# Full-row attention matmuls with two separate energy and scan pairs, in place of half-row ones

## The edit

Every attention matmul takes all 128 array rows and adds to one bank for each channel tile, so the lower accumulators, their copy, and the join go. The bank pair that this frees lets every scan unit be 1,024 wide: one reduction and one exponential for each group. A group's first energy and scan matmul stand at its head, and the second ones between channel tile 0 and channel tile 1.

```diff
-        acc_t = [ps(f"acct_{c}", [128, QC]) for c in range(CT)]
-        accb = ps("accb", [128, CT * QC])
-        acc_b = [accb[:, c * QC:(c + 1) * QC] for c in range(CT)]
-        sc = [scw[:, k * 512:(k + 1) * 512] for k in range(2)]
-        wide = [scw, ee, accb]
+        acc = [ps(f"acc_{c}", [128, QC]) for c in range(CT)]
+        scv = ps("scv", [128, GW])
+        wide = [scv, scw, ee]
...
+        def bank_of(u):
+
+            return wide[u % 3] if u < UH else wide[1 - u % 2]
...
-            def attend(t, g, c, i, half):
+            def scan(u, k):
+                t, j, i = unit_at(u)
+                return pe.matmul(bank_of(u)[:, k * 512:(k + 1) * 512], U[t % 2][S0:S0 + KE, i * 128:(i + 1) * 128],
+                                 T[t // CH % 2][S0:S0 + KE, (j + k) * 512:(j + k + 1) * 512], start=True, stop=True)
+
+            def attend(t, g, c, i):
                 k, w, p = ((0, xh, Ph), (0, xl, Ph), (1, xh, Ph), (1, xl, Ph), (0, xh, Pl), (1, xh, Pl))[i]
                 s = (t * G + g) % RP
-                rows = slice(half * 64, (half + 1) * 64)
-                to = (acc_t, acc_b)[half][c]
-                return pe.matmul(to[:, :], w[rows, g * GM + k, c * 128:(c + 1) * 128], p[rows, s, k * QC:(k + 1) * QC],
+                return pe.matmul(acc[c][:, :], w[:, g * GM + k, c * 128:(c + 1) * 128], p[:, s, k * QC:(k + 1) * QC],
                                  start=g == 0 and i == 0, stop=g == G - 1 and i == 5)
+
+            def pair(e, u, k):
+                if 0 <= e < NG:
+                    mm = energy(e, k)
+                    if k == 1:
+                        mm.then_inc(e_done, 1)
+                if u < NG:
+                    mm = scan(u, k)
+                    if k == 1:
+                        mm.then_inc(s_done, 1)
...
-                if 0 <= e < NG:
-                    energy(e, 0)
-                if u < UH:
-                    scan_wide(u)
-                elif u < NG:
-                    scan(2 * u)
-                if 0 <= e < NG:
-                    energy(e, 1).then_inc(e_done, 1)
+                    if u >= UH + 1:
+                        pe.wait_ge(bsum_done, u - 1)
+                    elif u >= 3:
+                        pe.wait_ge(bsum_done, u - 2)
+                pair(e, u, 0)
...
                         for i in range(6):
                             if c == 0 and i == 4:
                                 pe.wait_ge(pl_done, n + 1)
-                            bot = attend(t, g, c, i, 1)
-                            top = attend(t, g, c, i, 0)
...
-                    if c == 0 and UH <= u < NG:
-                        scan(2 * u + 1)
+                            mm = attend(t, g, c, i)
...
+                    if c == 0:
+                        pair(e, u, 1)
...
-            def scale_top(t, c):
+            def scale(t, c):
                 dve.wait_ge(r_in, 16 * (t + 1))
...
-                nc.vector.tensor_tensor(tc[:, c, :], acc_t[c][:], R[:], ALU.mult).then_inc(top_done, 1)
-
-            def scale_bottom(t, c):
...
-            def join(t, c):
...
+                nc.vector.tensor_tensor(tb[:, c, :], acc[c][:], R[:], ALU.mult).then_inc(scaled, 1)
```

More of the change, by code:

```diff
@@ L31 @@
 GW = GM * QC
-SU = 2 * G
 LAG = 24
@@ L118, in attention @@
         xres = sb("xres", [128, 2, CT, QC], F32)
-        tc = sb("tc", [128, CT, QC], F32)
         R = sb("R", [128, QC], F32)
@@ L124, in attention @@
         rows_t = sb("rows_t", [128, 32], F32)
[L125 to L129, removed]
+        nb = sb("nb", [128, 2, G], F32)
+        bsum = sb("bsum", [128, 2, G], F32)
+        dd = sb("dd", [128, G], F32)
+        wg = sb("wg", [128, G], F32)
+        wd = sb("wd", [128, G], F32)
         negm = sb("negm", [128, QT], F32)
@@ L176, in attention @@
         r_in = sem("r_in")
-        top_done = sem("top_done")
-        bot_done = sem("bot_done")
         scaled = sem("scaled")
-        joined = sem("joined")
         e_done = sem("e_done")
@@ L196, in attention, with unit_at @@
         UH = LAG - 2
[L198 to L207, removed]
+        def unit_at(u):
+            t, w = divmod(u, G)
+            j, i = divmod(w, QT)
+            return t, 2 * j, i
+        def bank_of(u):
+            return wide[u % 3] if u < UH else wide[1 - u % 2]
         HEAD_F = {0: (0, 1, 2), 4: (3,)}
@@ L228, in part_groups @@
             if t == NT - 1:
-                return (1, 2, 3, 4, 5, 6)
+                return (4, 6)
             if t % CH == 0:
-                return (2, 5, 6, 11, 12, 13)
+                return (6, 13)
             if t % CH == CH - 1:
-                return (1, 2, 3, 6, 9, 12)
-            return (1, 3, 5, 11, 12, 13)
+                return (3, 12)
+            return (5, 13)
         def split_at(t, g):
@@ L297, in scan_rows @@
                 if t >= 2:
-                    sp.wait_ge(s_done, unit_count(SU * (t - 1) - 1))
+                    sp.wait_ge(s_done, G * (t - 1))
                     sp.wait_ge(ue_in[t % 2], 16 * (t // 2))
@@ L327, in load_r @@
                 if t >= 1:
-                    sp.wait_ge(top_done, CT * t)
                     sp.wait_ge(scaled, CT * t)
@@ L464, in _ @@
                         pe.wait_ge(fp_done, h - 1)
-                    project(h // 2, (h % 2 * 2, h % 2 * 2 + 1), acc_t[h % 2])
+                    project(h // 2, (h % 2 * 2, h % 2 * 2 + 1), acc[h % 2])
                 if 0 <= e < NG:
@@ L469, in _ @@
                     else:
-                        pe.wait_ge(bsum_done, (UH - 2) // 3 * 3 + 2)
+                        pe.wait_ge(bsum_done, UH - 1)
                     if e % (G * CH) == 0:
@@ L505, in _ @@
                         if g == 0 and t > 0:
-                            pe.wait_ge(top_done, CT * (t - 1) + c + 1)
-                            pe.wait_ge(bot_done, CT * (t - 1) + c + 1)
+                            pe.wait_ge(scaled, CT * (t - 1) + c + 1)
                         if n == 0 and c == 0:
                             pe.wait_ge(fp_done, 2 * FU)
-                            pe.wait_ge(bsum_done, (UH - 3) // 3 * 3 + 3)
                         for i in range(6):
@@ L513, in _ @@
                                 pe.wait_ge(pl_done, n + 1)
-                            bot = attend(t, g, c, i, 1)
-                            top = attend(t, g, c, i, 0)
[L516 to L521, removed]
-                    if c == 0 and UH <= u < NG:
-                        scan(2 * u + 1)
+                            mm = attend(t, g, c, i)
+                        if c == 0 and g == G - 1:
+                            mm.then_inc(acc_done, 1)
+                        if c == CT - 1:
+                            mm.then_inc(av_done, 1)
+                    if c == 0:
+                        pair(e, u, 1)
                     if c == 0 and projected(t, g) is not None:
@@ L529, in _ @@
             pe.wait_ge(p_done, NG)
-            pe.wait_ge(bsum_done, unit_count(SU * NT - 1))
+            pe.wait_ge(bsum_done, NG)
             pe.wait_ge(wk_done, 1)
@@ L550, in exps, with block_sum @@
                 else:
-                    act.wait_ge(av_done, 2 * (e - RP + 1))
+                    act.wait_ge(av_done, e - RP + 1)
                     nc.scalar.activation(Ph[:, e % RP, :], ee[:], ACT.Exp).then_inc(p_done, 1)
[L554 to L568, removed]
+            def block_sum(u):
+                t, g = divmod(u, G)
+                act.wait_ge(nmax_done, u + 1)
+                nc.scalar.activation(bank_of(u)[:], bank_of(u)[:], ACT.Exp, bias=nb[:, t % 2, g:g + 1],
+                                     accum_out=bsum[:, t % 2, g:g + 1]).then_inc(bsum_done, 1)
             def copy_f(s, h, bank):
@@ L590, in _ @@
                 for h in HEAD_F.get(u, ()):
-                    copy_f(h // 2, h % 2, acc_t[h % 2])
+                    copy_f(h // 2, h % 2, acc[h % 2])
                     if h == 1:
                         first_rows()
-                if g == 0 and t >= 1:
-                    copy_bottom(t - 1, 1)
                 if 0 <= e < NG:
                     exps(e)
[L598 to L605, removed]
+                if u < NG:
+                    block_sum(u)
                 if g == 8 and 0 <= t + 1 < NT:
@@ L615, in _ @@
                     act.wait_ge(xt_in[m % XB], 16 * (m // XB + 1))
-                    act.wait_ge(av_done, 2 * ((b * CH - 1) * G + k + 1))
+                    act.wait_ge(av_done, (b * CH - 1) * G + k + 1)
                     nc.scalar.copy(xh[:, 2 * k:2 * k + 2, :], landed[m % XB][:, 2 * p:2 * p + 2, :]).then_inc(xh_done, 1)
@@ L643, in split_f, with block_max @@
                                                Fp[s % 2][rows, :], ALU.mult, ALU.add).then_inc(hl_done, 1)
[L645 to L649, removed]
+            def block_max(u):
+                t, g = divmod(u, G)
+                dve.wait_ge(s_done, u + 1)
+                nc.vector.tensor_reduce(nb[:, t % 2, g:g + 1], bank_of(u)[:], AX.X, ALU.max,
```

(70 more changed lines are left out.)

## The computation

```python
# x: (4, 256, 64, 64); N = 4096 pixels; w1: (16, 256)
xf = x.reshape(B, C, N)
f = jnp.einsum('kc,bcn->bkn', w1, xf) + b1[None, :, None]
energy = jnp.einsum('bkn,bkm->bnm', f, f)
attention = jax.nn.softmax(energy, axis=-1)
out = jnp.einsum('bcm,bnm->bcn', xf, attention)
x = x + out.reshape(B, C, H, W) * 0.1
# then a binarised 3x3 convolution, batch normalisation over (0, 2, 3), and the residual
a, bw = sign(x), alpha * sign(w)
y = conv(a, bw)
return (y - mu) * rsqrt(var + 1e-5) * gamma + beta + x
```

## The kernel as it stood

| | before |
|---|---|
| median time | 1951.24 us (1951.19 to 1951.3, 2 runs) |
| the profiled execution: span | 1948.8 us |
| mean granted TensorE clock | 0.981 |
| TensorE matmul busy | 1885.5 us, 97%, 15,232 instructions |
| TensorE weight load busy | 1643.1 us, 84% |
| VectorE busy | 1710.8 us, 88% |
| ScalarE busy | 1416.6 us, 73% |
| GpSimd busy | 917.6 us, 47% |

### Profiler output for the unedited kernel

The page is one execution under the profiler, slowest core; times in us unless marked ns, Lnnn a source line. Parts: engine busy times, 40 slices in busy tenths (PEclk is TensorE's granted clock), DMA queues, the critical chain, the costliest instruction groups (busy, mean ns, idle before and its releaser), DMA issues. The chain is left out here.

```text
span 1948.8 us, 39991 instructions
## 1 busy us (share of the span) xinstructions
PE 1885.5 (97%) x15232; PEld 1643.1 (84%) x15232; DVE 1710.8 (88%) x2373; ACT 1416.6 (73%) x2787; POOL 917.6 (47%) x616
## 2 busy tenths in 40 slices
PE   6899999999999999999999999999999999999992
PEld 2799999999999989999999999999998898874440
DVE  7788888889998888999988888899989898858788
ACT  5777777778877777778777777788777777653335
POOL 5444444444444444444444444444444444259941
PEclk7899999999999999999999999999999999999996
DMA  7111211112211111022112110122111012235019
GB/s 224 32 43 59 63 32 44 32 65 65 67 50 57 56 41 41 31 73 93 58 50 70 32 38 22 39 78 65 32 32 31 32 33 79 100 117 228 1 42 389
DMA packets 57518, 133.37 MB, mean 68 GB/s; under 512 B 9840, under 2 KB 9840, under 8 KB 56432
## 3 DMA queue, kind: packets, MB, share of 16 engines
q1 hardware_dynamic: 57232, 130.71, 20.0%
q10 hardware_dynamic: 96, 0.10, 0.0%
HBM read 84.45 MB, written 33.62 MB: 61 GB/s over the span
## 5 line engine op out<-in xcount | busy, mean ns | idle before, releaser
L836 POOL CAST Ph<-P 128x1024 fp32r<-128x1024 f32 x496 | 733.7, 1479 | 893.9 <-ACT P L547 893.9
L558 ACT ACTIVATE scw<-scw,nb 128x512 f32<-128x512 f32 (+1 forms) x988 | 655.8, 664 | 310.9 <-DVE nb L649 310.5
L649 DVE TENSOR_REDUCE nb<-scw 128x1 f32<-128x512 f32 (+1 forms) x988 | 681.6, 690 | 150.4 <-PE scw L436 144.8
L454 PE MATMUL accb<-Ph,xh 64*128 64x512 f32 x2048 | 806.6, 394 | 1.2 <-ACT tb L568 1.2
L454 PE MATMUL acct<-Ph,xh 64*128 64x512 f32 x2048 | 803.0, 392 | 0.0
L454 PE MATMUL accb<-Ph,xl 64*128 64x512 f32 x2048 | 801.0, 391 | 0.0
L454 PE MATMUL acct<-Ph,xl 64*128 64x512 f32 x2048 | 796.4, 389 | 0.0
L659 DVE TENSOR_TENSOR Pl<-P,Ph 128x1024 fp32r<-128x1024 f32 x512 | 627.0, 1225 | 19.0 <-ACT Ph L552 14.6
L454 PE MATMUL acct<-Pl,xh 64*128 64x512 f32 x2048 | 635.8, 390 | 0.0
L454 PE MATMUL accb<-Pl,xh 64*128 64x512 f32 x2048 | 632.2, 388 | 0.0
L547 ACT ACTIVATE P<-ee 128x1024 f32<-128x1024 f32 x512 | 525.9, 1027 | 70.4 <-PE ee L427 51.5
(11 more groups left out here) (174 smaller groups left out, 1275.0 us busy)
## 6 DMA issues: line engine op xcount, KB each, us to landing
wk<-xt SPq DMA_DIRECT2D x32, 512.0 KB, 4.0
xres<-x SPq DMA_DIRECT2D x32, 512.0 KB, 3.9
x<-xres SPq DMA_DIRECT2D x32, 512.0 KB, 2.7
xr<-x SPq DMA_DIRECT2D x24, 512.0 KB, 8.6
out<-xr SPq DMA_DIRECT2D x24, 512.0 KB, 4.6
R<-rd SPq DMA_DIRECT2D x32, 256.0 KB, 3.2
xn<-x SPq DMA_DIRECT2D x16, 512.0 KB, 12.9
An<-x SPq DMA_DIRECT2D x12, 512.0 KB, 5.2
```

The lines of the kernel that those rows point to most:

```text
L454: return pe.matmul(to[:, :], w[rows, g * GM + k, c * 128:(c + 1) * 128], p[rows, s, k * QC:(k + 1) * QC], start=g == 0 and i == 0, stop=g ...
L558: nc.scalar.activation(to, to, ACT.Exp, bias=nb[:, t % 2, w:w + 1], accum_out=bsum[:, t % 2, w:w + 1]).then_inc(bsum_done, 1)
L649: nc.vector.tensor_reduce(nb[:, t % 2, w:w + 1], of, AX.X, ALU.max, negate=True).then_inc(nmax_done, 1)
L836: nc.gpsimd.tensor_copy(Ph[:, e % RP, :], P[:, e % 2, :]).then_inc(ph_done, 1)
```

## Expected

TensorE was taken to bound the attention: 3.15 us of matmuls (0.11 gained) plus 0.40 for four switches gives 3.55 us a group. The net 0.28 over 512 groups adds about 145 us: 2090 us predicted, range 1960 to 2210.

## Measured

The edit cost 31.2% of the run time.

The changed kernel takes 2561.45 us (2560.09 and 2562.8, 2 runs) against 1951.24 us: 1.312 times as long, 95% interval 1.310 to 1.315. That is 610 us more, or 1.19 us in each of the 512 groups.

What follows compares the result with a forecast made beforehand.

Steps and rivals of the forecast that it cites:

- TensorE bounds the attention, and lighter work on VectorE and ScalarE gains nothing: Attention stage: TensorE has no idle time, 3.26 us a group; work taken from VectorE and ScalarE is not on the path.
- The same number of slots, with 0.224 us for a full-row step, a gain of 0.11 us: Attention matmuls: 24 half-row become 12 full-row in the same 12 slots; a group's matmuls take 3.15 us, gaining 0.11.
- Four switches at 0.10 us: Each group, into and out of both half-row pairs: four layout changes at 0.10 us cost 0.40 us.
- The reading of 0.22 us on the way back: From projection back to attention in the earlier trace: 0.22 us lost; the lower 0.10 us was taken instead.
- The strongest way to the other side: Layout switches cost nothing, full rows run at 0.218 us: group 3.08 us, kernel about 1860 us; over 2% faster, chance 0.15.

## Afterwards

### Why the prediction was right on the direction and far too low on the size

**Outcome and its causes.** The kernel went from 1951.24 to 2561.45 us, 610 us or 1.19 us for each of 512 groups. About two thirds is the cost of changing TensorE between two half-row matmuls and one full-row matmul, four times a group: when VectorE forms Pl ahead of its reduction, which takes away TensorE's wait for Pl and nothing else on TensorE, the kernel takes 2349.29 us, 393 us over the kernel before on the same chip, 0.77 us a group. The other third, 212 us or 0.41 us a group, is TensorE waiting for Pl, which takes 2.03 us on VectorE instead of 1.22 because GpSimd's rounding of P has started just before it.

**TensorE bounds the attention, and lighter work on VectorE and ScalarE gains nothing: right for before, incomplete for after.** The prediction summed TensorE's work alone. Before, TensorE was busy for all 200 us of the stage read. After the change two thirds of the loss is indeed on TensorE. But the sum stopped at the engine that was the bottleneck, and counted VectorE's work rather than its order.

**The same number of slots, with 0.224 us for a full-row step, a gain of 0.11 us: the slots right, the gain too high.** When energy and scan too are given full rows, with a constant operand, 16 full-row fp32 matmuls take 3.63 us, 0.227 each, against 0.233 for a half-row pair. For the twelve of attention that is 12 x 0.006 = 0.07 us, of the prediction's 0.11. The changed kernel itself shows steps of 0.23 to 0.24 us, so there the gain was 0.07 us at the most.

**Four switches at 0.10 us: the mechanism right, the size half of the real one. This is the first step that failed.** The prediction read 0.10 us for the way into a projection and 0.22 for the way out, and took the lower value for all four, since a change of rows alone might be cheaper than one of columns. It is not. The way in and the way out cost 0.41 us together (steps of 0.33, 0.43 and 0.34 us where 0.23 would be usual), 0.82 us for four switches against the prediction's 0.40. Two comparisons of kernels agree with these steps. With both energy and scan pairs moved to the head of the group, two switches fewer and the same work, the kernel takes 2130.78 us, 218 us less than the 2349.29 us of the kernel with Pl ahead of the reduction, and TensorE waits for Pl in neither: 0.21 us a switch. With Pl ahead of the reduction and full rows for energy and scan, no switch at all and two more steps of 0.227 us a group, it takes 2166.6 us, 183 us less: 0.81 us for the four. The 0.10 us that the prediction read before the first projection matmul is only half of a switch. With two half-row pairs in a row both directions show about 0.10 us before the first matmul of the new layout and 0.11 behind it, where that matmul's row lasts 0.49 us instead of 0.39. The reading of 0.22 us on the way back, which took in both halves, was the right size, and four of it would have made 0.88. The Trainium skill says in "TensorEngine Tiling (Array Packing)", section "Key Properties", that changing the tiling mode, not only the tile, drains TensorE. The trace of the changed kernel agrees as far as it goes: the last full-row matmul starts at 903.51 and ends in its record at 903.90, and the first loads of the half-row layout start only at 903.83 and 903.84, while inside a layout a load starts 0.11 us behind the start of the matmul before it (904.38 behind 904.27). How much of the 0.2 us is a drain, and how much the load of 0.18 us that is no longer hidden, no run separates.

**What the prediction left out: a ring through VectorE. This is the second step that failed, and it is missing from the sum.** The scores of a group's wide scan unit are complete only with the pair between the channel tiles; the reduction of 1.23 us waits for them and stands in front of Pl on VectorE; the Pl matmuls come before the next such pair. With Pl at 1.22 us this ring would take 4.45 - 0.81 = 3.64 us, an estimate from the rows and less than the 4.02 us that TensorE needs with its switches. But the next group's P is ready soon after that same pair (ScalarE, 902.33 to 903.36), so in the changed kernel's trace GpSimd's rounding (1.04 us) starts at 903.42, just before Pl at 903.51, and Pl takes 2.03 us. That makes the ring 4.45 us, and the ring sets the group. With the rounding held back until Pl is done Pl takes 1.22 us and the kernel 2355.0 us, although the reduction still comes first; with Pl ahead of the reduction it takes 2349.29 us. With both pairs at the head Pl stays at 1.91 us, and TensorE does not wait for it. The kernel before had the same collision with the other engine losing: there Pl started 0.51 us ahead of the rounding and took 1.22 us, and the rounding took 1.60 instead of 1.04. The page "SBUF — State Buffer" of the Trainium skill, section "Who interferes with whom", says that a VectorE instruction with two SBUF inputs contends with a GpSimd instruction that reads SBUF, and that the order of issue decides which of them blocks. The trace agrees: the rounding ends at 904.46, and Pl ends 1.08 us later, at 905.54, as if nearly all of its 1.22 us came behind it.

**The strongest way to the other side, that weights load behind the running matmuls over a switch, so that it costs nothing and the kernel takes 1860 us, is excluded.** Loads do so within a layout (one starts at 904.38 under the matmul of 904.27) and not over the switches read, and a switch costs 0.21 us.

**The balance.** Switches 0.82 us less at most 0.07 gained by the full-row step is 0.75 to 0.82, measured 0.77; with the wait for Pl of 0.41 this makes 1.18 of the 1.19 us. Had the prediction taken 0.82 for the switches, its sum would have come to about 2310 us, and missed the wait for Pl.

### What to carry to other kernels

Count the changes of TensorE's array layout in a loop and price them from the trace, each with the matmul that follows it: here 0.2 us apiece in either direction, nearly a whole 512-column matmul. Keep matmuls of one layout together, or give the small ones the full rows: 16 full-row matmuls took 3.63 us where 12 with two concurrent pairs between them took 4.02. Then follow each operand round the loop in the order in which the engines issue, since an engine with 25% of its time free can still hold the ring, and check which of VectorE and GpSimd starts first where their instructions now overlap.

### What the runs showed of the hardware

- The cost of a switch between two half-row matmuls and one full-row matmul: 0.41 us for the way in and out, about 0.2 us in either direction, at the full clock. The same is lost where no semaphore is waited on.
- The step of a full-row fp32 matmul of 512 columns is close to that of two concurrent half-row ones, 0.227 and 0.233 us, and a bf16 one of the convolution takes 0.218.
- A VectorE subtraction of two 128x1024 SBUF operands took 1.22 us alone and 2.03 us when a GpSimd cast of 1.04 us had started 0.09 us ahead; started 0.51 us ahead of the cast, it kept its 1.22 us and the cast took 1.60.
